# Query and key rows spread into head pairs by SBUF-to-SBUF copies instead of selector matmuls

**Trace summary.** How to read it: one execution, slowest core, us unless ns; L and a number is a source line. 1 busy time by engine, 2 the same in 40 slices (tenths; PEclk the granted TensorE clock), 3 DMA queues, 4 the chain that set the end, 5 groups by cost and what they waited for, 6 DMA issues and landing times.

```text
span 402.6 us, 7203 instructions
## 1 busy us (share of the span) xinstructions
PE 350.5 (87%) x2704; PEld 283.0 (70%) x2704; DVE 269.7 (67%) x590; ACT 207.8 (52%) x481; POOL 91.9 (23%) x149
## 2 busy tenths in 40 slices
PE   5996799989799998977577778989899989999996
PEld 2442777879677897956455565867578766879996
DVE  0025679793587975589997898998887778522412
ACT  0015279625467655622865575478552855861231
POOL 0004334645421924660010220010010000001100
PEclk9999699998899998999788899999999999999999
DMA  8999200010400000030000000000000000000001
GB/s 306 406 414 297 80 2 2 2 34 1 135 2 0 0 0 0 0 120 0 2 1 2 0 2 2 1 2 2 0 2 0 2 2 2 0 2 2 0 20 60
DMA packets 7578, 19.15 MB, mean 48 GB/s; under 512 B 1248, under 2 KB 4064, under 8 KB 7040
## 3 DMA queue, kind: packets, MB, share of 16 engines
q1 hardware_dynamic: 5392, 16.41, 11.7%
q10 hardware_dynamic: 2160, 2.38, 1.7%
HBM read 18.00 MB, written 0.79 MB: 47 GB/s over the span
## 4 chain that ended last, share of the span: by engine, by line
PE 56%; DVE 26%; ACT 10%; issue 5%; POOL 2%; DMA 1%; POOLq 0%; DVEq 0%
PE psum L942 10%; PE psum L913 7%; ACT big L560 6%; DVE smax L768 6%; PE psum L1204 5%; PE psum L1144 5%; PE psum L1059 4%; PE psum L1212 4%; PE psum L1024 4%; DVE qk_wide L760 2%; DVE qsum L680 2%; PE psum L1050 2%; PE psum L1071 2%; DVE stats L619 2%; PE psum L1042 2%
## 5 line engine op out<-in xcount | busy, mean ns | idle before, releaser
L942 PE MATMUL psum<-qk_wide 128*128 128x256 f32 (+1 forms) x288 | 54.6, 350 | 11.3 <-POOL qk_wide L385 6.8
L768 DVE TENSOR_REDUCE smax<-psum 128x4 f32<-128x1024 f32 x48 | 56.6, 1214 | 5.1 <-PE psum L1071 4.8
L942 PEld LDWEIGHTS psum<-qk_wide 128*128 128x128 f32 x288 | 46.8, 216 | 17.3 <-issue 10.6
L560 ACT ACTIVATE big<-psum,smax 128x256 f32<-128x256 f32 x96 | 44.0, 487 | 23.1 <-DVE smax L768 23.1
L370 POOL TENSOR_TENSOR vareps<-moments,epsilon 128x2 f32<-128x2 f32 x20 | 5.4, 272 | 157.6 <-DVE moments L624 157.5
L1071 PE MATMUL psum<-qk_wide 64*128 64x256 f32 x288 | 29.9, 312 | 7.7 <-ACT big L560 3.4
L913 PE MATMUL psum<-big,mid 128*128 128x512 f32 x64 | 29.8, 627 | 4.9 <-DMA big<-im 4.9
L1071 PEld LDWEIGHTS psum<-qk_wide 64*128 64x128 f32 x288 | 21.6, 188 | 16.9 <-issue 13.5
L1144 PE MATMUL psum<-big,mid 128*32 128x256 f32 x384 | 25.8, 423 | 3.3 <-DVE mid L777 1.5
L567 ACT ACTIVATE big<-psum 128x1024 f32<-128x1024 f32 x24 | 23.2, 1026 | 9.1 <-PE psum L1071 9.1
L913 PEld LDWEIGHTS psum<-big,mid 128*128 128x128 f32 x64 | 12.8, 203 | 20.4 <-issue 15.5
(11 more groups left out here) (165 smaller groups left out, 764.3 us busy)
## 6 DMA issues: line engine op xcount, KB each, us to landing
big<-im SPq DMA_DIRECT2D x8, 512.0 KB, 8.1
big<-im SPq DMA_DIRECT2D x4, 1024.0 KB, 18.6
lw<-wl SPq DMA_DIRECT2D x3, 768.0 KB, 5.8
lw<-wl SPq DMA_DIRECT2D x6, 256.0 KB, 13.4
lw<-w_fc SPq DMA_DIRECT2D x2, 576.0 KB, 5.1
mid<-cw ACTq DMA_DIRECT2D x8, 128.0 KB, 8.5
a_w<-w_a SPq DMA_DIRECT2D x2, 432.0 KB, 19.5
out<-os SPq DMA_DIRECT2D x4, 192.0 KB, 1.9
```

What stands on the lines that cost most here:

```text
L560: last = nc.scalar.activation(probs[:, p % 2, u, r, x, :], s[:, r, x, :], ACT.Exp, bias=smax[:, p, u // G, h:h + 1], accum_out=ssum[:, b, ...
L768: nc.vector.tensor_reduce(smax[:, q, u // G, 4 * (u % G):4 * (u % G) + 4].rearrange("p (x r) -> p r x", x=2), slot(part, k).rearrange("p ( ...
L942: last = mm(out_, stationary(x), moving(y), start=(n == 0), stop=(n == 2))
```

**Old kernel.**

| what | value |
|---|---|
| time, median of three runs | 404.69 us (403.65 to 404.92) |
| span of the profiled execution | 402.6 us |
| busy over the span: TensorE, VectorE, ScalarE, GpSimd | 350.5, 269.7, 207.8, 91.9 us |
| 190 to 210 us: TensorE, VectorE, ScalarE busy | 13.35, 18.80, 15.91 us |
| 250 to 270 us: the same | 17.96, 19.74, 10.86 us |
| 330 to 350 us: the same | 19.79, 14.43, 13.62 us |
| 370 to 390 us: the same | 20.00, 5.61, 6.39 us |
| first attention: parts ready, first score product | 183.47, 187.94 us |
| store of 192 KB on SyncE's queue, issue to landing | 1.9 us |
| load of 576 KB on SyncE's queue, issue to landing | 5.1 us |

**Computes.**

```python
# first attention (a1): softmax over the QUERY axis
q = jnp.einsum('bsd,hde->bhse', x, Wq) + bq[None, :, None, :]
k = jnp.einsum('bsd,hde->bhse', x, Wk) + bk[None, :, None, :]
scores = jnp.einsum('bhqe,bhke->bhqk', q, k) * scale
probs = jax.nn.softmax(scores, axis=2)
...
# second attention (a2): softmax over the key axis
q = (xa @ wq.T + bq).reshape(B, N, HEADS, HD).transpose(0, 2, 1, 3)
k = (xa @ wk.T + bk).reshape(B, N, HEADS, HD).transpose(0, 2, 1, 3)
s = jax.nn.softmax(jnp.einsum('bhqd,bhkd->bhqk', q, k) / np.float32(np.sqrt(HD)), axis=-1)
```

**Modification.** The selector matmuls, their casts and the selector table are gone. The weights' columns are regrouped on the host, so that 32 rows of `qk_parts` hold two heads in an order that a copy can spread: each copy moves 32 partitions of 3,072 bytes to every fourth partition of half of the pairs of `qk_wide`, twelve copies an attention, all on SyncE's queue. GpSimd scales the query weights and biases once; GpSimd (queries) and ScalarE (keys) fill `qk_wide` once, zeros and the constant rows. `qk_parts` is doubled. The maxima of a2 are packed into 24 rows, transposed by two matmuls instead of twelve, copied from PSUM by VectorE and placed by one more copy on the same queue; an attention that reuses a half of `qk_wide` after an a2 first has those rows zeroed by a copy. ORDER loses the `rep` entries and the second `a2.mT` unit; the rest keeps its sequence.

```diff
@@ SyncE
+            def spread_heads(p):
+                z = p % 2
+                for kind, base in (("q", 0), ("k", AP2)):
+                    for o, slots in enumerate((SLOTS_HI[kind], SLOTS_LO[kind])):
+                        for s in slots:
+                            for j in range(2):
+                                rows_ = slice(64 * (kind == "k") + 32 * j, 64 * (kind == "k") + 32 * j + 32)
+                                sp.dma_start(qk_wide[s::SLOTS, z, base + G * j:base + G * (j + 1), :].bitcast(f32),
+                                             qk_parts[rows_, z, o, :, :].bitcast(f32)).then_inc(wide_in[z], 16)
+            sp.wait_ge(wide_set, 2)
+            for part, u, i in ORDER:
+                if part == "at.qk":
+                    sp.wait_ge(parts_set, i + 1)
+                    if i >= 2:
+                        sp.wait_ge(full["at.s"], 6 * (i - 1))
+                        if INSTANCES[i - 2][0] == "a2":
+                            sp.wait_ge(negmax_zeroed, 1)
+                            sp.dma_start(qk_wide[MAXSLOT::32, i % 2, 0:AP2, :].bitcast(f32),
+                                         zeros).then_inc(wide_in[i % 2], 16)
+                    spread_heads(i)
+                elif part == "a2.mT":
+                    sp.wait_ge(done["a2.mT"], i + 1)
+                    sp.dma_start(qk_wide[MAXSLOT::32, INSTANCES.index(("a2", i)) % 2, 0:AP2, :].bitcast(f32),
+                                 max_rows).then_inc(max_in, 16)
@@ GpSimd, between the layers and the tail
+            pool.wait_ge(a1_in, 48)
+            pool.wait_ge(a2_in, 64)
+            for k in range(2):
+                w = a_wqkv[k][:, :, 0:G * P].rearrange("p c (m e) -> p c m e", m=G)[:, :, :, 0:64]
+                nc.gpsimd.tensor_scalar(w, w, AD ** -0.5, None, ALU.mult)
+                c = cols_of(f"qkb{k + 1}")[0:64, :]
+                last = nc.gpsimd.tensor_scalar(c, c, AD ** -0.5, None, ALU.mult)
+            last.then_inc(scaled, 1)
+            pool.wait_ge(full["ff1"], L * B)
+            pool.wait_ge(wlo_set, 2 * L + 1)
+            nc.gpsimd.memset(qk_wide[:, :, 0:AP2, :].bitcast(f32), 0.0).then_inc(wide_set, 1)
             pool.wait_ge(av_zeroed, L)
             nc.gpsimd.memset(av[:, :, :, SUMROW:SUMROW + 1], 1.0).then_inc(ones_set, 1)
@@ ScalarE, before the tail
+            nc.scalar.activation(qk_wide[:, :, AP2:2 * AP2, :].rearrange("p z a n -> p z (a n)"),
+                                 col("maxrows").unsqueeze(2).broadcast_to([P, 2, AP2 * N]),
+                                 ACT.Identity).then_inc(wide_set, 1)
...
-                elif part == "a2.rep":
...
-                            last = nc.scalar.activation(qk_wide[:, z, 4 * u + a0:4 * u + a1, :], s[:, a0:a1, :],
-                                                        ACT.Identity, bias=bias)
@@ VectorE
-                elif part == "a1.rep":
...
-                    nc.vector.tensor_copy(qk_wide[:, z, 4 * u:4 * u + 4, :],
-                                          slot("a1.rep", k).rearrange("p (a n) -> p a n", a=4)
-                                          ).then_inc(done["a1.rep"], 1)
...
                 elif part == "a2.mT":
...
-                    nc.vector.tensor_tensor(q, slot("a2.mT", k)[:, 0:N * n].rearrange("p (a n) -> p a n", a=n),
-                                            q.bitcast(f32), ALU.add).then_inc(done["a2.mT"], 1)
+                    nc.vector.tensor_copy(max_rows.bitcast(f32r), slot("a2.mT", b)[0:24, 0:N]
+                                          ).then_inc(done["a2.mT"], 1)
@@ TensorE
-            pe.wait_ge(sel_cast, 1)
+            pe.wait_ge(scaled, 1)
...
-                    for x in range(4):
-                        kind = 0 if 4 * u + x < AP2 else 2
-                        at = slice(64 * (x // 2), 64 * (x // 2) + 64)
-                        for o in range(2):
-                            last = mm(s[:, N * x:N * (x + 1)], selr[at, x % 2, kind + o, :], qk_parts[at, o, u, :],
-                                      start=(o == 0), stop=(o == 1))
...
                 elif part == "a2.m":
-                    pe.wait_ge(done["a2.rep"], 3 * (b + 1))
+                    pe.wait_ge(wide_in[q % 2], WIDE[q])
...
                 elif part == "at.s":
-                    pe.wait_ge(done["a1.rep"] if a == "a1" else done["a2.mT"], (3 if a == "a1" else 2) * (b + 1))
+                    if a == "a1":
+                        pe.wait_ge(wide_in[p % 2], WIDE[p])
+                    else:
+                        pe.wait_ge(max_in, 16 * (b + 1))
```

More of the change, by code:

```diff
@@ L44 @@
 SUMROW = 16
-MAXROW = 48
+SLOTS = 4
+MAXSLOT = 3
+SLOTS_HI = {"q": (0, 1), "k": (0, 2)}
+SLOTS_LO = {"q": (2,), "k": (1,)}
+NM = 96
 COL = {}
@@ L79 @@
 INSTANCES = [("a1", 0), ("a1", 1), ("a1", 2), ("a2", 0), ("a1", 3), ("a2", 1), ("a2", 2), ("a2", 3)]
-UNITS = {"at.s": 6, "a2.m": 6, "a1.rep": 3, "a2.rep": 3, "a2.mT": 2, "fc1": 2}
+UNITS = {"at.s": 6, "a2.m": 6, "fc1": 2}
 NO_UNIT = ("an", "scale", "z", "zn", "pvout", "nm", "hn")
 ORDER_TEXT = """
-lnfT:0 head:0 lnfT:1 head:1 an:0 lnfT:2 head:2 lnfT:3 a1.xT:0 an:1 an:2 at.qk:0 at.v:0 a1.xT:1 a1.rep:0:0
-a1.rep:0:1 a1.rep:0:2 at.v:1 at.s:0:0 at.s:0:1 at.s:0:2 at.qk:1 at.s:0:3 at.s:0:4 a1.rep:1:0 a1.rep:1:1 at.s:0:5
@@ L89 @@
[L89 to L103, removed]
@@ L104 @@
-a2.nT:3 a2.r4:3 fc1:2:1 a2.o:3 hn:3 outT:1 fc2:2 hT:3 down:1 fc1:3:0 fc1:3:1 up:0 selT:1 fc2:3 outT:2 up:1
-outT:3 down:2 down:3 selT:2 selT:3 up:2 up:3
+lnfT:0 head:0 lnfT:1 head:1 an:0 lnfT:2 head:2 lnfT:3 a1.xT:0 an:1 an:2 at.qk:0 at.v:0 a1.xT:1 at.v:1 at.s:0:0
+at.s:0:1 at.s:0:2 at.qk:1 at.s:0:3 at.s:0:4 at.s:0:5 head:3 a1.xT:2 scale:0 at.s:1:0 at.s:1:1 at.s:1:2 at.qk:2
+at.s:1:3 at.pv:0 at.s:1:4 pvout:0 at.s:1:5 a1.o:0 scale:1 at.s:2:0 z:0 at.s:2:1 at.pv:1 pvout:1 at.s:2:2 zn:0 an:3
+a1.o:1 a2.zT:0 at.s:2:3 at.s:2:4 at.s:2:5 at.qk:3 at.v:2 at.v:3 z:1 a2.r1:0 a2.rg:0 a2.r2:0 a1.xT:3 scale:2 zn:1
@@ new lines @@
+a2.m:0:0 a2.m:0:1 a2.m:0:2 a2.m:0:3 at.pv:2 a2.r3:0 pvout:2 a2.m:0:4 a2.m:0:5 a2.zT:1 nm:0 at.qk:4 a2.r1:1 a2.mT:0
+a1.o:2 at.s:3:0 at.s:3:1 at.s:3:2 at.s:3:3 at.s:3:4 z:2 zn:2 at.v:4 at.s:3:5 at.s:4:0 at.s:4:1 at.s:4:2 at.qk:5
+at.pv:3 pvout:3 a2.zT:2 a2.cT:0 a2.r4:0 a2.nT:0 a2.rg:1 at.s:4:3 at.s:4:4 at.s:4:5 at.qk:6 scale:4 a2.r2:1 a2.o:0
+a2.m:1:0 at.v:5 at.pv:4 a2.r3:1 pvout:4 a2.m:1:1 hn:0 a1.o:3 a2.m:1:2 hT:0 a2.m:1:3 z:3 a2.m:1:4 a2.m:1:5 nm:1
+fc1:0:0 a2.r4:1 a2.m:2:0 fc1:0:1 zn:3 a2.mT:1 a2.m:2:1 a2.zT:3 fc2:0 a2.m:2:2 a2.r1:2 at.s:5:0 at.qk:7 outT:0
@@ new lines @@
+at.s:5:1 at.s:5:2 a2.m:2:3 at.s:5:3 down:0 at.s:5:4 a2.m:2:4 at.s:5:5 a2.m:2:5 nm:2 a2.rg:2 a2.mT:2 a2.m:3:0
+at.pv:5 at.s:6:0 pvout:5 a2.m:3:1 at.s:6:1 a2.m:3:2 at.s:6:2 a2.cT:1 at.s:6:3 at.s:6:4 a2.m:3:3 at.v:6 at.s:6:5
+a2.nT:1 a2.m:3:4 a2.m:3:5 a2.r2:2 a2.o:1 at.pv:6 a2.r3:2 nm:3 pvout:6 a2.r1:3 hn:1 a2.mT:3 hT:1 selT:0 a2.cT:2
+at.s:7:0 at.v:7 a2.nT:2 a2.r4:2 at.s:7:1 at.s:7:2 at.s:7:3 a2.o:2 at.s:7:4 at.s:7:5 fc1:1:0 a2.rg:3 a2.r2:3 hn:2
+fc1:1:1 at.pv:7 hT:2 pvout:7 a2.r3:3 fc2:1 a2.cT:3 fc1:2:0 a2.nT:3 a2.r4:3 fc1:2:1 a2.o:3 hn:3 outT:1 fc2:2 hT:3
@@ L106 @@
+down:1 fc1:3:0 fc1:3:1 up:0 selT:1 fc2:3 outT:2 up:1 outT:3 down:2 down:3 selT:2 selT:3 up:2 up:3
 """
@@ L124, with build @@
 NORM_OF = numbers(("an", "z", "zn", "hn"))
+WIDE = []
+for _p in range(len(INSTANCES)):
+    _n = 12 + (_p > 1 and INSTANCES[_p - 2][0] == "a2")
+    WIDE.append(16 * _n + (WIDE[_p - 2] if _p > 1 else 0))
 NSLOT = 4
 DVE_NORMS = (2, 3)
-def build(nc, im0, im1, cw, wl, lcols, lrows, cols, rows, ident_d, selectors, w_head, w_a1, wo_a1, w_a2, wo_a2,
+def build(nc, im0, im1, cw, wl, lcols, lrows, cols, rows, ident_d, w_head, w_a1, wo_a1, w_a2, wo_a2,
           w_r, w_ro, w_fc1, w_fc2, w_down, w_up, out):
@@ L167, in build @@
         xT = big[0:EH, 12288:14336].rearrange("p (b c n) -> p b c n", b=B, c=2)
-        negmax = big[:, 14336:15872].rearrange("p (t h e) -> p t h e", t=TPB, h=AH)
+        negmax = big[:, 14336:14528].rearrange("p (t e) -> p t e", t=TPB)
+        max_rows = big[0:24, 14592:14848]
         av = mid[:, 0:3072].rearrange("p (t h e) -> p t h e", t=NT, h=AH)
@@ L182, in build @@
         zs = zs_flat[:, :].rearrange("p (t d) -> p t d", t=NT)
-        sel_f32 = zs_flat[:, 0:1024]
-        selr = sb("selr", 1024, f32r)[:, :].rearrange("p (v k m) -> p v k m", v=2, k=4)
-        qk_parts = sb("qk_parts", 2 * G * N, f32r)[:, :].rearrange("p (o g n) -> p o g n", o=2, g=G)
+        qk_parts = sb("qk_parts", 2 * 2 * G * N, f32r)[:, :].rearrange("p (z o g n) -> p z o g n", z=2, o=2, g=G)
+        zeros = big[0:24, 14848:15104]
         wide_flat = sb("qk_wide", 2 * 2 * AP2 * N, f32r)
@@ L230, in build @@
         qrec = sb("qrec", NT * NH)[:, :].rearrange("p (t h) -> p t h", t=NT)
[L231 to L234, removed]
+        smax = big[:, 15104:15296].rearrange("p (b t h) -> p b t h", b=2 * B, t=TPB)
+        ssum = big[:, 15296:15392].rearrange("p (b t h) -> p b t h", b=B, t=TPB)
```

(112 more changed lines are left out.)

**Forecast.** VectorE, ScalarE and their waits were to bound the tail until about 290 us, then mostly TensorE's chain. Start +5, first copies +2, early attentions -6, VectorE -4, maxima +3, TensorE -9, last wait +1: -8 us, 396.7 us, range 385 to 411.

**After the run.** The edit cost 10.2% of the run time.

The changed kernel took 444.98 us (median of 4; 443.0 to 445.29) against 404.17 us before (402.83 to 404.92): 1.102 times the time, with an interval of 1.096 to 1.108. It is slower by 40.8 us, far outside the forecast range.

A forecast was written before the change was run, and what follows sets the result against it.

The forecast's parts named there:

- The copies' price: Each attention: twelve copies at 0.3 to 0.4 us of issue on one queue, then a landing, about 6.5 us in all.
- The landing: End of each attention's copies: a landing like the store's, 1.9 us.
- only the first attention would show its copies: Attentions of the tail: the first loses 2 us to its copies; later ones have 8 us and more of room.
- The last of these: Last attention: its copies must wait for scores, which costs about 1 us.
- The forecast's own way to slower: Early attentions: if twelve copies take 11 us, not 6.5, waits at some four attentions make about 413 us; slower had 0.28.
- The start: Start of the tail: TensorE waits for GpSimd to scale weights, VectorE comes behind a memset; 5 us later.
- Weight and bias scaling: Start of the tail: GpSimd scales the weights after its last rstd, some 2 us.
- The fill of 3,072 columns: Start of the tail: a memset of 2.8 us, with VectorE's first tail operation behind it.
- The maxima behind the twelve copies: First a2: the maxima's copy queues behind the fourth a1 attention's twelve copies, +3 us.
- The forecast gain: Tail, from removed products, casts and transposes: -6 us early attentions, -4 VectorE at 250 to 270 us, -9 TensorE's last part.

**Why the prediction was wrong.**

**What made the kernel slower.** The twelve copies of an attention are issued one after another on one queue, 0.64 us each, and the score products of five of the eight attentions stood waiting at the end of that row. With two of the twelve copies left in, and nothing else changed, the kernel took 416.6 us instead of 445.0: 28.4 of the 40.8 us hang on the ten others, with the low clock that follows the waits for them. With all twelve at a third of the bytes the spacing did not move (594 ns of issue against 595) and the kernel still took 440.3 us, so bytes and bandwidth explain 4.7 us at most. The Trainium skill, "Perfetto Trace Analysis", section "What 'DMA-bound' means", describes a bound in the issuing engine's sequencer, whose track is then solid with DMA work that is not data movement; this trace agrees, with SyncE's issue gapless through a burst and the DMA engines at 0.50. The same section advises large descriptors; here rows of 1,024 and of 3,072 bytes cost the same issue, and fewer copies were what helped.

**The copies' price** was put at 0.3 to 0.4 us of issue, read from loads from memory of 576 KB, and 6.5 us in all. It measured 0.64 us from copy to copy and 9.4 us from parts to scores. The landing was sized about right, 2.3 us against 1.9. A copy of 24 KB within the on-chip memory also cost 0.57 us of issue, and a store of 192 KB to memory 0.33, so size was the wrong thing to read the price from. What makes such a copy dearer to issue stays open.

**The step that failed worst** was that only the first attention would show its copies, since later ones had 8 us and more between parts and scores. In the old trace this held for the second and third attention (8.6 and 10.8 us), but not for the first and the last of the second kind (a2), with 6.1 and 7.0 us. And the distance was filled in part by the very selector products and casts that the change took out: with two copies it was 5.1, 7.0, 4.8 and 6.3 us at these four. The forecast counted that time twice, as room for the copies and as a gain. With twelve copies it was 9.4, 9.5, 9.2 and 11.9 us, and the score products waited for copies: 8.0 us at the first attention, and 5.1, 2.6, 4.3 and 5.6 us at these four. The last of these, whose copies also had to wait for earlier scores, was forecast at 1 us. The forecast's own way to slower, 413 us from waits at some four attentions if the copies took 11 us, had this mechanism right and its size wrong: 9.4 us were enough, and the time was 445 us, with the start, the queued maxima and the clock on top.

**The start** was forecast 5 us later; the first transpose came 7.8 us later and the first projection 10.5. Weight and bias scaling took 4.7 us instead of 2, one small multiply of 64 by 3 elements 2.15 us of it, and TensorE idled 7.1 us. The fill of 3,072 columns was sized right, 2.65 us against 2.8, but VectorE's first operation of the tail did not wait for it; it waited for TensorE's products. With the scaling moved ahead of the layers and the fills into the tail, 10.2 us came back (434.8 us), because it also ended a low clock in the products that follow.

**The maxima behind the twelve copies** were seen and priced at 3 us; the wait was 9.4 us, as the whole burst of 7.5 us was ahead of them. Issued first, they let the kernel finish at 440.0 us, 5.0 us earlier.

**TensorE's clock** was not in the forecast at all. Behind the long waits for copies or scaling the granted clock was low and the following products took up to twice as long: the projection behind the first scores 5.4 us instead of 2.9. From the first to the second attention's scores the clock (third number from the end) was 0.59 in the changed kernel and 0.79 before:

```profile
206.00:225.00 19.00, 10.43 (x46) 7.79 (x46) 11.55 (x17) 11.60 (x49) 0.90 (x2) 0.59 0.23 63
```

```profile
188.00:203.00 15.00, 10.43 (x69) 8.08 (x70) 13.88 (x16) 11.28 (x48) 0.00 (x0) 0.79 0.00 1
```

The Trainium skill, "TensorE: Matmul & The Clock Gate", section "HAM oscillation", names waits for DMA as what sends the engine back to its lower clock; the trace agrees, with 0.59 granted behind a wait of 8.0 us for copies. A wait for GpSimd's scaling did the same, and the old durations (0.38 us for two transposes, 2.86 us for the projection) were back as soon as that idle time was taken away.

**The forecast gain** from the removed products and casts was 19 us: 6 in the early attentions, 4 on VectorE between 250 and 270 us, 9 on TensorE's last part. In the changed kernel no stage shows any of it, though VectorE is 15.9 us less busy: the engines wait in that time. With two copies an attention the early part did show 4.0 us (53.95 us from the first scores to those of the first a2, 57.95 before). The rest did not come: from the first a2's second scores to the end that kernel took 145.8 us, 142.7 before, with two projections on the way at 3.9 and 5.5 us instead of 2.9 each.

Even with the start freed, two copies and the maxima first the kernel took 410.3 us, 1.6% more than before. A part of that remainder goes with a wait of 3.05 us for the maxima's copy, where two additions from PSUM had done the work, and with a clock of 0.67 in the 20 us after it; how much each makes was not tried apart. Whether a second issuing queue would pay was not tried either.

**What to carry to other kernels.**

A DMA that replaces work on an engine is priced by its chain: the number of issues in a row on its queue times the spacing that the trace shows for that kind of copy, plus a landing, counted from the last producer to the first consumer. Distance measured in the old trace may not be counted as room when the change itself removes the work that filled it. On a queue that serves two consumers, look for the short urgent copy behind the long burst; and where TensorE waits for several microseconds, add what a lower clock takes from the products behind the wait.

**What else the runs showed.**

A GpSimd multiply of 64 by 3 elements took 2.15 us the first time and 0.22 us the second. Beside it VectorE's two normalisations, 0.60 us in the trace before, took 3.23 us, and ended at 176.45 us, just as the long multiply did (176.54); what held both up is not shown. And the issue of a copy did not follow its bytes: 0.60 us for 96 KB and for 32 KB in 32 rows, 0.57 us for 24 KB in 24 rows, 0.33 us for a store of 192 KB.
